# Attention and experts on one core: routing weights behind the rows, inverse sums through DRAM, output projection in three float32r products

**Profile.** How to read it: one execution, slowest core, us unless ns; L and a number is a source line. 1 busy time by engine, 2 the same in 40 slices (tenths; PEclk the granted TensorE clock), 3 DMA queues, 4 the chain that set the end, 5 groups by cost and what they waited for, 6 DMA issues and landing times. The chain is left out here.

```text
span 895.7 us, 22501 instructions
## 1 busy us (share of the span) xinstructions
PE 828.4 (92%) x8495; PEld 688.8 (77%) x8495; DVE 670.5 (75%) x1871; ACT 591.1 (66%) x1798; POOL 398.2 (44%) x358
## 2 busy tenths in 40 slices
PE   8899999999999999999999999999999988599375
PEld 7787888888788878887888788878887768477163
DVE  4786566887888788878887888788878748377055
ACT  3588667866786678677967796779677741045342
POOL 3644332366336633663457346724672442146300
PEclk9799999999999999999999999999999999899699
DMA  8812030204020301120001000100020379592485
GB/s 308 278 42 72 1 95 2 72 21 127 15 67 30 78 21 53 46 59 2 2 4 27 1 2 4 27 2 2 3 27 2 128 210 326 132 269 72 170 305 205
DMA packets 51403, 74.11 MB, mean 83 GB/s; under 512 B 10675, under 2 KB 43811, under 8 KB 51168
## 3 DMA queue, kind: packets, MB, share of 16 engines
q1 hardware_dynamic: 38400, 61.69, 21.1%
q10 hardware_dynamic: 7088, 6.88, 3.8%
q0 software_dynamic: 5808, 4.09, 1.6%
HBM read 50.49 MB, written 34.66 MB: 95 GB/s over the span
## 5 line engine op out<-in xcount | busy, mean ns | idle before, releaser
L660 ACT ACTIVATE probs<-sc,neg_max 128x256 f32<-128x256 f32 x512 | 236.6, 492 | 6.1 <-DVE neg_max L812 5.5
L604 ACT ACTIVATE probs_t<-tb 128x512 f32<-128x512 f32 x256 | 139.6, 594 | 101.6 <-PE tb L1345 100.3
L518 POOL TENSOR_TENSOR rope_a<-rope_a,rope_b 128x512 f32<-128x512 f32 x80 | 103.1, 1289 | 224.0 <-DVE rope_b L799 224.0
L805 DVE TENSOR_REDUCE row_max<-sc 128x4 f32<-128x1024 f32 x128 | 156.0, 1219 | 35.3 <-PE sc L1333 35.3
L1345 PE MATMUL tb<-ident,probs 128*128 128x128 f32 x1024 | 139.2, 277 | 9.5 <-issue 5.5
L1345 PEld LDWEIGHTS tb<-ident,probs 128*128 128x128 f32 x1024 | 111.9, 141 | 22.5 <-issue 13.7
L1359 PE MATMUL tb<-probs_t,v 128*64 128x256 f32 x1024 | 124.6, 385 | 0.0
L1382 PE MATMUL op<-wo,heads_t 128*128 128x256 f32 x512 | 122.2, 382 | 0.8 <-DVE heads_t L835 0.8
L205 POOL TENSOR_TENSOR q_t<-rope_a,q_t 128x512 fp32r<-128x512 f32 x64 | 82.7, 1292 | 89.4 <-ACT q_t L637 89.3
L660 ACT ACTIVATION_READ_ACCUMULATOR probs<-sc,neg_max 128x1 f32 x512 | 115.5, 226 | 0.0
L1333 PE MATMUL sc<-k_t,q_t 32*128 32x256 f32 x3072 | 110.8, 289 | 0.0
(11 more groups left out here) (207 smaller groups left out, 1436.5 us busy)
## 6 DMA issues: line engine op xcount, KB each, us to landing
expert_rows_out<-zero SPq DMA_DIRECT2D x8, 1536.0 KB, 6.5
w_gate_up<-in_w_gate_up SPq DMA_DIRECT2D x16, 768.0 KB, 9.8
gathered<-expert_rows_out SPq DMA_DIRECT2D x8, 1536.0 KB, 8.6
w_down<-in_w_down SPq DMA_DIRECT2D x16, 384.0 KB, 12.6
expert_rows_in<-zero SPq DMA_DIRECT2D x1, 3264.0 KB, 12.9
mod_b<-modulation ACTq DMA_DIRECT2D x8, 384.0 KB, 6.5
rows<-expert_rows_in SPq DMA_DIRECT2D x13, 192.0 KB, 9.0
w_raw<-in_wqkv SPq DMA_DIRECT2D x8, 256.0 KB, 8.4
```

The source lines that it names most:

```text
L518: nc.gpsimd.tensor_tensor(rope_a[:, job.par], rope_a[:, job.par], rope_b[:, job.par], ALU.add).then_inc(roped, 1)
L604: nc.scalar.activation(dst, tb[bank][:, :], ACT.Copy).then_inc(drained[bank], 1)
L660: nc.scalar.activation(probs[:, par, i, h], sc[:, h, i], ACT.Exp, bias=neg_max[:, par, i, h:h + 1], accum_out=row_sum[:, par, i, h:h + 1]) ...
L805: nc.vector.tensor_reduce(row_max[:, par, :, heads].rearrange("p i h -> p h i"), sc[:, heads], AX.X, ALU.max)\
```

**Starting point.**

| what | value |
|---|---|
| median of 3 runs | 899.43 us |
| profiled execution, its own time | 897.51 us |
| its span | 895.7 us |
| busy TensorE / VectorE / ScalarE / GpSimd, of the span | 92% / 75% / 66% / 44% |
| busy in 350 to 440 us: TensorE, VectorE, ScalarE | 88.29, 75.83, 68.30 of 90 us |
| granted TensorE clock in 350 to 440 us | 1.00 |
| in the step from 399.75 us: masks of the next scores start, then the scores | 406.75, 407.29 us |
| last output projection starts | 737.6 us |
| first gather of rows by token starts, last result ends | 841.38, 893.12 us |

**Reference program.**

```python
h = layernorm(x) * (1 + ca) + sa
q, k, v = h @ Wq + bq, h @ Wk + bk, h @ Wv + bv          # rotary on q and k
scores = where(abs(i - j) <= 128, q @ k.T, -1e9)
probs = softmax(concat([scores, sinks]))[..., :-1]        # the sum includes the sink
x = x + ga * ((probs @ v) @ Wo + bo)
h = layernorm(x) * (1 + cb) + sb
scores = sigmoid(h @ gate_w)                              # 4 of 8 groups, then 6 experts
w = 2.5 * chosen / sum(chosen)
y = sum over chosen experts e of w_e * down_e(silu(gate_e(h_e)) * up_e(h_e))
x = x + gb * (y + shared(h))
```

**Patch.** The routing weights, which VectorE looked up per rank after the scatter, are now written behind each row that is scattered (row length 272 to 352 values); ScalarE applies them when it copies an expert's output out, per pair of experts. The final sum uses the plain identity and plain additions. The inverse sums are transposed as they are (8 x 128), copied to SBUF, stored to DRAM, and read back spread over 64 partitions each. The heads and the output weights are split into a high and a low part in float32r, and the output projection is the sum of three products of them. The masks' products now stand ahead of the transpose of the sums, and that ahead of the scores. The buffer of early rows moves to memory that attention has left.

```diff
-ROW = M + 16
+META = 16
+TAIL = META + E // 2
+ROW = M + 2 * TAIL
...
-        names += [f"P{h}" for h in range(R)] + ["SUMS", HEADS_UNIT]
+        names += ["SUMS", "P0", "P1", "P2", "P3", HEADS_UNIT]
...
+            def spread_inverse(n):
+
+                await_drained(sp, n + 1, "SUMS")
+                sp.dma_start(inv_dram, inv_t[:]).then_inc(inv_out, 16)
+                sp.wait_ge(inv_out, 16 * (n + 1))
+                if n > 0:
+                    sp.wait_ge(heads_done, n)
+                sp.dma_start(sums_t[:], inv_dram.rearrange("(c r) p -> c (r p)", c=2).unsqueeze(1).to_broadcast((2, D, 2 * S)))                    .then_inc(sums_in, 16)
...
+            def out_weights_low(s):
+                pool.wait_ge(wo_hi_done, s + 1)
+                split(nc.gpsimd, k["wo_hi"][:, 2 * s:2 * s + 2], k["wo_lo"][:, 2 * s:2 * s + 2], k["wo"][:, 2 * s:2 * s + 2])\
+                    .then_inc(wo_lo_done, 1)
...
-            def widen_inverse(n, par):
-
-                act.wait_ge(inv_done, n + 1)
-                nc.scalar.activation(inv_wide[:], inv_sum[:, par].unsqueeze(3).to_broadcast((P, NT, R, D)),
-                                     ACT.Copy).then_inc(inv_wide_done, 1)
+            def heads_high(n):
+                act.wait_ge(heads_done, n + 1)
+                if n > 0:
+                    act.wait_ge(op_done, n)
+                nc.scalar.activation(heads_hi[:], heads_t[:], ACT.Copy).then_inc(heads_hi_done, 1)
...
-            def sums_out(n):
-                if n > 0:
-                    act.wait_ge(heads_done, n)
-                copy_out(n + 1, "SUMS", sums_t[:])
...
+            def turned_sums(n):
+                bank = await_full(dve, n + 1, "SUMS")
+                nc.vector.tensor_copy(inv_t[:], tb[bank][0:R * NT, 0:P]).then_inc(drained[bank], 1)
...
                 product = await_full(dve, n + 1, HEADS_UNIT)
-                await_drained(dve, n + 1, "SUMS")
+                dve.wait_ge(sums_in, 16 * (n + 1))
                 if n > 0:
-                    dve.wait_ge(op_done, n)
+                    dve.wait_ge(heads_lo_done, n)
...
+            def heads_low(n):
+                dve.wait_ge(heads_hi_done, n + 1)
+                split(nc.vector, heads_hi[:], heads_lo[:], heads_t[:]).then_inc(heads_lo_done, 1)
...
-            def turn_inverse(n):
-                pe.wait_ge(inv_wide_done, n + 1)
+            def turn_sums(n, par):
+
+                pe.wait_ge(inv_done, n + 1)
+                if tickets.after_values[n + 1, "SUMS"]:
+                    pe.wait_ge(heads_done, n)
                 bank = claim(n + 1, "SUMS")
-                for m in range(2):
-                    for i in range(NT):
-                        last = nc.tensor.transpose(tb[bank][:, m * S + i * P:m * S + (i + 1) * P],
-                                                   inv_wide[:, i, 2 * m:2 * m + 2].rearrange("p h d -> p (h d)"), ident[:])
-                last.then_inc(filled[bank], 1)
+                nc.tensor.transpose(tb[bank][0:R * NT, 0:P], inv_sum[:, par], ident[:]).then_inc(filled[bank], 1)
...
                 for i in range(NT):
                     for m in range(2):
-                        last = nc.tensor.matmul(op[:, i], heads_t[:, m, i * P:(i + 1) * P], k["wo"][:, s * 2 + m],
-                                                start=(s == 0 and i == 0 and m == 0),
-                                                stop=(s == HKV - 1 and m == 1), skip_group_check=True)
+                        rows = slice(i * P, (i + 1) * P)
+                        terms = ((heads_hi, k["wo_hi"]), (heads_hi, k["wo_lo"]), (heads_lo, k["wo_hi"]))
+                        for j, (a, w) in enumerate(terms):
+                            last = nc.tensor.matmul(op[:, i], a[:, m, rows], w[:, s * 2 + m],
+                                                    start=(s == 0 and i == 0 and m == 0 and j == 0),
+                                                    stop=(s == HKV - 1 and m == 1 and j == 2), skip_group_check=True)
...
+                if exists(n):
+                    masks(n)
+                if exists(n - 1):
+                    turn_sums(n - 1, 1 - par)
                 if exists(n):
                     scores(n, n % HKV // R, par)
...
-                if exists(n - 1):
-                    turn_inverse(n - 1)
...
-                        last = nc.tensor.matmul(bank[:, n * M:(n + 1) * M], diag[:, s % 2, n, j], gathered[:, s % GATHERS, n, j],
+                        last = nc.tensor.matmul(bank[:, n * M:(n + 1) * M], ident[:], gathered[:, s % GATHERS, n, j],
...
-                nc.scalar.activation(out_rows[:, a % OUTS].rearrange("s p m -> s (p m)"), pd[a % 2][:], ACT.Copy)\
-                    .then_inc(out_done, 1)
+                if a == 0:
+                    act.wait_ge(early["meta_in"], 32)
+                for pair in range(CHUNK // 2):
+                    at = a * (CHUNK // 2) + pair
+                    nc.scalar.activation(out_rows[:, a % OUTS, pair], pd[a % 2][:, pair * M:(pair + 1) * M], ACT.Copy,
+                                         scale=meta[:, at, META + at:META + at + 1]).then_inc(out_done, 1)
...
-                    for n in range(NT):
-                        so_far = pg[par][:, n * M:(n + 1) * M] if j == RANKS_PE else total[:, par, n]
-                        nc.vector.scalar_tensor_tensor(total[:, par, n], gathered[:, g, n, j],
-                                                       slot_weight[:, b * NT + n, j:j + 1], so_far,
-                                                       ALU.mult, ALU.add).then_inc(combine_step, 1)
-                    steps += NT
+                    so_far = pg[par][:].rearrange("p (n m) -> p n m", n=NT) if j == RANKS_PE else total[:, par]
+                    nc.vector.tensor_tensor(total[:, par], so_far, gathered[:, g, :, j], ALU.add).then_inc(combine_step, 1)
+                    steps += 1
```

More of the change, by code:

```diff
@@ L163, in build @@
         ident = sb("ident", [P, P])
-        slot_weight = sb("slot_weight", [P, B * NT, K])
         early = dict(
-            rows=sb("rows", [HALF, ROWS, 2, M]), rows_in=[ctx.enter_context(nc.semaphore(f"rows_in{i}")) for i in range(ROWS)],
-            meta=sb("meta", [P, E // 2, ROW - M]), meta_in=ctx.enter_context(nc.semaphore("meta_in")))
+            rows_in=[ctx.enter_context(nc.semaphore(f"rows_in{i}")) for i in range(ROWS)],
+            meta_in=ctx.enter_context(nc.semaphore("meta_in")))
         with ExitStack() as c:
@@ L194, in build, with attention @@
             proj_end = nc.sbuf_base
+            wo_at = nc.sbuf_base
             k.update(wo=sa("wo", [P, H * D // P, M]))
+            k.update(
+                wo_lo=nc.alloc_sbuf_tensor_at("wo_lo", [P, H * D // P, M], F32R, offset=wo_at),
+                wo_hi=sa("wo_hi", [P, H * D // P, M], F32R))
             w = expert_weights(nc, ctx, base, proj_end)
             late = {n: c.enter_context(nc.semaphore(n)) for n in ("wo_in", "zero_out", "ffn_in")}
-            attention(nc, t, k, w, early, late, xbuf, ybuf, mod_dram)
-        experts(nc, t, w, early, x, ident, slot_weight, xbuf, ybuf, mod_dram)
+            attention(nc, t, k, w, early, late, xbuf, ybuf, mod_dram, inv_dram)
+        experts(nc, t, w, early, x, ident, xbuf, ybuf, mod_dram)
 def split(dve_or_pool, hi, lo, full):
     return dve_or_pool.tensor_tensor(lo, full, hi.bitcast(F32), ALU.subtract)
-def attention(nc, t, k, w, early, late, xbuf, ybuf, mod_dram):
+def attention(nc, t, k, w, early, late, xbuf, ybuf, mod_dram, inv_dram):
     x, ident = k["x"], k["ident"]
@@ L242, in attention @@
         heads_t = sb("heads_t", [P, 2, S])
+        heads_hi = sb("heads_hi", [P, 2, S], F32R)
+        heads_lo = sb("heads_lo", [P, 2, S], F32R)
         attention_end = nc.sbuf_base
-        more_expert_weights(nc, w, attention_end)
+        more_expert_weights(nc, w, attention_end - ROWS_BYTES)
+        early["rows"] = nc.alloc_sbuf_tensor_at("rows", [HALF, ROWS, 2, M], F32, offset=w["at"])
         row_max = sb("row_max", [P, 2, NT, R])
@@ L247, in attention @@
         sink_arg = sb("sink_arg", [P, 2, NT, R])
-        sink_exp = sb("sink_exp", [P, 2, NT, R])
-        row_sum = sb("row_sum", [P, 2, NT, R])
-        inv_sum = sb("inv_sum", [P, 2, NT, R])
+        sink_exp = sb("sink_exp", [P, 2, 2, R // 2, NT])
+        row_sum = sb("row_sum", [P, 2, 2, R // 2, NT])
+        inv_sum = sb("inv_sum", [P, 2, R * NT])
+        inv_t = sb("inv_t", [R * NT, P])
         gate_a = sb("gate_a", [P, 1, M])
@@ L327, in attention @@
             sem(n) for n in ("scores_done", "row_max_done", "neg_max_done", "sink_arg_done", "probs_done", "sink_exp_done"))
-        total_done, inv_done, inv_wide_done, heads_done, op_done = (
-            sem(n) for n in ("total_done", "inv_done", "inv_wide_done", "heads_done", "op_done"))
+        total_done, inv_done, inv_out, sums_in, heads_done, op_done = (
+            sem(n) for n in ("total_done", "inv_done", "inv_out", "sums_in", "heads_done", "op_done"))
```

(86 more changed lines are left out.)

56 lines of the change are left out of this document (29 added, 27 removed).

**Estimate beforehand.** TensorE was taken to set the pace in attention, busy 88.29 of 90 us. 899.4 + 45 (its work) + 10 (waits) - 5 (end) gave about 950 us, 8 in 10 between 934 and 975; slower 0.92.

**Effect.** Slower: a run takes 10.5% more time than it did.

The kernel took 994.88 us (median of 4 runs, 990.3 to 995.4) against 899.64 us before: ratio 1.1049, 95% interval 1.1014 to 1.1085. That is 95 us more, 45 above the forecast and 20 above the upper end of its range.

The account below looks back on a forecast made before the run.

Parts of the forecast that it names:

- the products: Output projection on TensorE: 8 float32 products become 24 float32r ones, 1.73 us to about 2.86, 1.1 us more a step.
- the waits: Attention steps: transpose of inverse sums behind the masks, 0.1 to 0.2 us a step, plus way through DRAM; together 5 to 12 us.
- TensorE's longer work: Attention stage: output projection 1.1 us more, transposes 0.4 less; net 0.7 us a step, 45 us over 64 steps.
- 5 back at the end: After attention: no 3.0 us wait for scaled identities, VectorE's two last ranks 1.4 instead of 1.8 us per batch; about 5 us.
- the transposes saved: TensorE in each attention step: of four transposes of the widened inverse sums one stays, 0.4 us less.
- a slower TensorE gives VectorE time to catch up: Attention steps: reason why waiting for the inverse sums, ready at 408.35 against masks' end at 407.29, counted only 0.1 to 0.2 us.
- The estimate of 7 to 8 us for store and read: Inverse sums through DRAM: small store and 256 KB broadcast need about 7 to 8 us, mostly fitting in about one step.

**Why the forecast had the direction right and the cause wrong.**

**The main cause.** The new way of the inverse sums, a narrow transpose, a copy and DRAM, costs 77 of the 95 us: with the sums widened and transposed on chip as before, and all else of the change kept, the kernel took 917.6 us instead of 994.9. With the output projection in float32 again, it is 62 us (965.1, one run, against 902.7). In the traces of the first pair it is 80 us: 49 in the seven later sequences, 16 in the first, 15 after the attention.

- **In the steps it is mainly the hand-over between VectorE and TensorE, not the latency of the DMA alone.** Each step now has a short chain that crosses between two engines, whose instructions stand in a fixed order in the program: VectorE makes the inverse sums, TensorE transposes them, VectorE copies the result, and only then goes on to the row maxima. Before, ScalarE stood between them and took both ends of the chain (widening and copy out). Whoever comes first now waits: between 80 and 790 us TensorE 55.3 us for the sums and VectorE 24.7 us for the transpose. With the transpose moved behind the scores, TensorE waited only 7.5 us for it, but VectorE 53.3 us, and the time did not fall (1001.0 us in one run). When every step was scaled with the first group's sums, read two steps ahead, so that no later step waited for the DMA, only 12 us came back (982.6 us), and with the transpose behind the scores as well 21 (974.2 us). When transpose, copy and store were then left out too, the seven sequences fell from 651.6 to 625.7 us, which is what they take with the sums on chip. So in the traces about 6 of the 49 us went with the wait for the DMA, 17 with the place of the transpose after that, and 26 with the hand-over itself, waits and work together (transpose and copy take 0.47 us a step, which in 56 steps is as much). These shares hang on the order in which the causes were taken away, since moving the transpose alone gained nothing; and the 6 and the 17 run into each other, because the traced execution of the kernel with the early read alone was 5 us slower than its median.

- **In the first sequence it is mainly the queue.** The first store of 4 KB stands behind the zeroing of 4,224 KB on SyncE. The timeline of SyncE and VectorE in the changed kernel:

```profile
36.22 0.63 SPq L524 DMA_DIRECT2D expert_rows_in<-zero  x1
37.51 5.68 SPq L462 DMA_DIRECT2D inverse_sums<-inv_t  x1
50.35 0.57 SPq L466 DMA_DIRECT2D sums_t<-inverse_sums  x1
...
58.22 0.69 DVE L866 TENSOR_TENSOR heads_t<-tb,sums_t 128x512 f32<-128x512 f32 x1 [10.65 <-DMA sums_t<-inverse_sums]
```

  The store was asked for at 37.51, its end let the read go at 50.35, and VectorE stood still for 10.65 of the 16 us. While the store was under way the 16 DMA engines were busy for 82% (36.2 to 42.0 us) and 88% (42.0 to 50.3) of the time; a store without such traffic took 1.2 us. From 50.30 to 58.20 no compute engine but GpSimd did anything.

- **At the end it is, by the trace, SyncE's program order.** SyncE now has to see the last sums through before it comes to the expert weights. The first load of them in the kernel before, then in the changed one:

```profile
706.86 0.33 SPq L1569 DMA_DIRECT2D w_gate_up<-in_w_gate_up  x1
```

```profile
804.90 0.43 SPq L1601 DMA_DIRECT2D w_gate_up<-in_w_gate_up  x1
...
866.37 11.79 SPq L1664 DMA_DIRECT2D meta<-expert_rows_in  x2
```

  That is 31 us before the last attention product (738.0) and 16 us (820.7). The weights then stand in the way of the rows and their tails, whose two transfers took SyncE 11.79 us to ask for, against 2.02 before. With the sums on chip the first load was asked for 32 us before that product again, and the end came back (157.2 us after the attention, against 172.6). That it is the late loads which lengthen the end is read from the trace; no run changed them alone.

**The steps that failed: the products and the waits.** The forecast was 45 us for TensorE's longer work, 10 for waits and 5 back at the end. That the kernel became slower was right, in part by luck: TensorE's work did not grow. The way of the sums with its waits, put at 5 to 12 us, cost 77 (62 with the float32 projection), and the products, put at 45 us, cost 15 to 30, and not on TensorE.

**The products.** The forecast counted the output projection as 8 float32 products of 0.216 us, and so 24 after the change, 1.1 us more a step; less 0.4 for the transposes saved, 45 us in all. The program has four products a step (two halves of the rows, two halves of the heads), and the profile writes each float32 product as two records: 512 records of 64 steps. So a float32 product takes 0.43 us, and a float32r one 0.119. Twelve of these take 1.60 us where four took 1.73. On TensorE the three products save 0.13 us a step instead of costing 1.1. The Trainium skill, page "FP8 and Floating Point Precision", section "TensorE Precision Notes", says that true FP32 takes 4 passes through the array. The trace has 3.6 times the float32r product, which fits if that takes one pass; the section does not say so, and nothing here shows it.

**What the three products do cost.** Between the two kernels with the sums on chip, one with the three products and one with a float32 product, lie 15 us (917.6 and 902.7 us), and with the way through DRAM 30 us (994.9 and 965.1 us, the latter one run). In the traces of the first pair it is 9.9 us in the seven later sequences and 3.8 in the first. This is not TensorE's work, which became shorter. The split puts a subtraction of 0.68 us on VectorE between the two row maxima and a copy of 0.63 us on ScalarE, in a chain from heads to high part to low part. That this chain is the reason is argued; no run put the split on other engines.

**The waits.** The forecast allowed 5 to 12 us for the transpose ahead of the scores and the way through DRAM together, on the ground that a slower TensorE gives VectorE time to catch up. Its own rows had the sums ready at 408.35 us and the masks done at 407.29: 1.06 us too late, which in 64 steps is 68 us, against the 58.3 us that TensorE then waited in all. The forecast wrote 0.1 to 0.2 us a step instead, which alone is 6 to 13 us and leaves nothing for the DRAM. TensorE did not become slower, and the new way of the sums became the main cost. The estimate of 7 to 8 us for store and read was near: in a step without other traffic the store took 1.2 us from its issue to the issue of the read (542.45 to 543.65), and a read asked for at 534.22 us let VectorE go on at 541.55, 7.3 us later: 8.5 us together. What was missing is that both ends of this way stand in VectorE's program, between the sums and the row maxima.

**The end.** A gain of 5 us was forecast from the weights behind the rows. The kernel with them alone took 902.7 us, ratio 1.005 (1.0027 to 1.0074). In its trace the end is 1.0 us longer than before: the waits for scaled identities are gone, but the places of the rows are known later, 51.5 instead of 47.6 us after the attention (the start of the comparison of slots at 793.6 with the attention's last product at 742.1, against 785.6 and 738.0). The tails that are read for it have 48 instead of 16 values and landed in 8.0 instead of 4.4 us; that this is the reason was not tested. Its seven sequences are 5.6 us longer; why is left open.

**The clock is not the main cause.** TensorE was granted 1.00 in 350 to 440 us and 0.96 in 440 to 530 of the changed kernel. After the stop of 2.22 us ahead of 454.70 it fell: in 456.60 to 459.70 the granted clock is 0.50, the lower of its two levels (1.2 GHz), and products start 0.21 us apart instead of 0.12. From 80 to 790 us the mean was 0.97, where the kernel before had 1.00 from 80 to 735. As an estimate from these two levels, 0.97 is 6% of 710 us at half clock, about 43 us, in which the same work at full clock would have taken some 21 us less, if all of it was on the path. But the kernel with the transpose behind the scores had 0.99 there, and took as long. What the clock adds was not measured by itself; in the shares above it is contained, as with the sums on chip the clock was 1.00 from 80 to 735 us.

**What to carry to other kernels.**

Divide records by the count of instructions in the program before pricing an operation: a float32 product stood in the profile as two records, and this alone turned a saving on TensorE into a forecast loss of 45 us. Where the rows show a result ready 1 us after another engine will want it, count that in every step unless something is shown to take it away. Before replacing wide work by a short chain between two engines, ask where both engines stand in their programs when each link comes due; here a transpose of 0.20 us had TensorE wait for up to 5.4 us ahead of it, and moving it only gave the wait to VectorE. A small transfer that is on the path of every step shares its queue and its engine's program with everything else there: look at what stands ahead of the first one and behind the last one.

**What the runs showed of the hardware.**

Three float32r products of high and low parts (0.36 us) are cheaper on TensorE than one float32 product (0.43 us) of the same 128x256.

The read of 256 KB that spreads the sums used about two of the 16 DMA engines. The stretch after one such read, with hardly anything else moving (core's busy us and counts by engine, then granted clock, DMA share, GB/s):

```profile
535.50:541.30 5.80, 4.55 (x40) 3.14 (x39) 3.49 (x8) 3.58 (x15) 4.17 (x4) 1.00 0.13 46
```

A share of 0.13 is 2.1 of 16 engines, and at 46 GB/s the 256 KB take 5.7 us (262,144 bytes by 46 GB/s). The Trainium skill, page "DMA: Bandwidth & Descriptors", section "Why a DMA increments its semaphore by 16 and not by 1", says that the engines of a transfer are the largest number up to 16 that divides the slowest dimension, other than one of size 1, of both its access patterns. The pattern on the DRAM side of this read has 2 in front (two halves, 64 copies, 512 values), that in SBUF 128 partitions, and the trace agrees; a read with 64 or 128 in front was not tried.
